# An early buffer for the first two B blocks, and a new order of loads and splits at the hand-over to the first group

### What does this kernel compute?

```python
x = x + ffn0(einsum('bsi,boi->bso', x, weight[itok_B_3_7]))
def lora_add(base, inp, A, B):
    t = einsum('bri,bni->bnr', A[0][lora], inp)
    return base + einsum('bor,bnr->bno', B[0][lora], t) * 0.5
gate = lora_add(einsum('bnh,fh->bnf', x, W_gate), x, A_gate, B_gate)
up   = lora_add(einsum('bnh,fh->bnf', x, W_up), x, A_up, B_up)
act  = silu(gate) * up
down = lora_add(einsum('bnf,hf->bnh', act, W_down), act, A_down, B_down)
x = x + ffn1(down)     # linear + bias + softmax-gated LoRA mix
```

### Which lines change?

B of blocks 0 and 1 of group 0 gets a buffer of its own, `b_first`, which GpSimd loads behind x1 of group 0; to make room, `adapter_at` and `counts` share memory with the mask. GpSimd's loads of `agu` wait for tile 12 instead of the sorted order alone, and the load of `wg_first` waits for tile 16 instead of tile 12. GpSimd no longer loads half of `bst`, and goes on to the rest of w_gate as soon as its first block is split. At the same point SyncE issues A-down and then blocks 2 to 5 of B for all eight sequences, ahead of the first two rows of W2 (before: four sequences of B, W2, A-down). ScalarE and VectorE split B's block 0 and t ahead of w_gate's third block, and take the last tile's evacuation and store last.

```diff
--- before.py
+++ after.py
@@ -161,9 +161,8 @@
         perm = before.place("perm", [1, NSLOT], I32)
         tile_adapter = before.place("tile_adapter", [1, NT], I32)
         mask_down = Z.place("mask_down", [P, 2, DR], F32)
-        adapter_at = Z.place("adapter_at", [1, NA], I32)
-
-        counts = Z.place("counts", [1, 8], I32)
+        adapter_at = before.place("adapter_at", [1, NA], I32)
+        counts = before.place("counts", [1, 8], I32)
         N_USED, N_PAIRS, LAST_TILE, N_STORED, N_SPLIT = range(5)
 
 
@@ -257,6 +256,7 @@
         bias0 = T2.place("bias0", [P, D], F32)
         y3 = T2.at
         xo0 = T2.place("xo0", [P, 2, D], F32)
+        b_first = T2.place("b_first", [P, 2, FO[2]], F32)
 
 
         t_f = Region(nc, Y.at, top).place("t_f", [P, 2, GT], F32)
@@ -315,8 +315,8 @@
         wg_first_loaded = sem("wg_first_loaded")
         wg_rest_loaded = [sem(f"wg_rest_loaded{r}") for r in range(4)]
         wg_hi_ready, wg_lo_ready, wu_tail_ready = sem("wg_hi_ready"), sem("wg_lo_ready"), sem("wu_tail_ready")
-        first_agu_loaded, first_x1_loaded, first_b_loaded = (
-            sem(n) for n in ("first_agu_loaded", "first_x1_loaded", "first_b_loaded"))
+        first_agu_loaded, first_x1_loaded, first_b_loaded, first_bst_loaded = (
+            sem(n) for n in ("first_agu_loaded", "first_x1_loaded", "first_b_loaded", "first_bst_loaded"))
         w2_loaded = [sem(f"w2_loaded{k}") for k in range(2)]
         stage_hi, stage_lo = sem("stage_hi"), sem("stage_lo")
         first_half_hi = sem("first_half_hi")
@@ -570,7 +570,10 @@
             sp.wait_ge(order_ready, 7)
             slots = of_group(0, slot_regs, lora_slot, NC2)
             sp.wait_ge(wg_hi_ready, 1)
-            load_b(0, slots, 0, range(SPT))
+            load_ad_whole(slots)
+            for j in range(GB):
+                sp.dma_start(bst[0][j * R:(j + 1) * R, :, FO[2]:FHC[0]], d["b_gu"][slots[j]][:, :, FO[2]:FHC[0]])\
+                    .then_inc(first_bst_loaded, 16)
             for k in range(WO):
                 sp.wait_ge(w2_stored[k], 16 * ((FB + 2 + WO - 1 - k) // WO))
 
@@ -586,7 +589,6 @@
 
             load_w2(0)
             load_w2(1)
-            load_ad_whole(slots)
             load_b(0, slots, 1)
             slots = of_group(1, slot_regs, lora_slot, NC2)
             at1 = of_group(1, regs, slot_at, NSLOT)
@@ -1125,15 +1127,17 @@
 
             def split_b(g, par, f):
                 h, k = int(f >= FH[0]), (par + f) % 2
-                if f == 0:
-                    if isinstance(g, int) and g == 0:
-                        act.wait_ge(first_b_loaded, 16 * SPT)
-                    act.wait_ge(bst_loaded[0], 16 * GB * g + 16 * SPT)
+                first = isinstance(g, int) and g == 0
+                if first and f in (0, 2):
+                    act.wait_ge((first_b_loaded, first_bst_loaded)[f // 2], 16 * GB)
+                elif f == 0:
+                    act.wait_ge(bst_loaded[0], 16 * GB * g)
                 elif f == FH[0]:
                     act.wait_ge(bst_loaded[1], 16 * GB * (g + 1))
                 wait(act, gu_done, g * FB + f - 1)
                 c0 = FO[f] - FO[h * FH[0]]
-                copy(b_hi[k][:, :, 0:FW[f]], bst[h][:, :, c0:c0 + FW[f]]).then_inc(b_hi_ready, 1)
+                src = b_first if first and f < 2 else bst[h]
+                copy(b_hi[k][:, :, 0:FW[f]], src[:, :, c0:c0 + FW[f]]).then_inc(b_hi_ready, 1)
 
             def split_ad(g, f, first):
                 if f == 0:
@@ -1151,10 +1155,10 @@
             act.wait_ge(order_ready, 7)
             split_agu(0)
             split_wg(1)
+            split_b(0, 0, 0)
+            split_wg(2)
+            split_t(0)
             store_x1(last_tile + 1, 1)
-            split_wg(2)
-            split_b(0, 0, 0)
-            split_t(0)
 
             def post(h, at):
                 if at == 0:
@@ -1560,8 +1564,9 @@
                 h, k = int(f >= FH[0]), (par + f) % 2
                 c0 = FO[f] - FO[h * FH[0]]
                 dve.wait_ge(b_hi_ready, g * FB + f + 1)
+                src = b_first if isinstance(g, int) and g == 0 and f < 2 else bst[h]
                 dve.scalar_tensor_tensor(b_x[k][:, :, 0:FW[f]], b_hi[k][:, :, 0:FW[f]].bitcast(F32), b_sign[:, bass.ds(g, 1)],
-                                         bst[h][:, :, c0:c0 + FW[f]], ALU.mult, ALU.add).then_inc(b_x_ready, 1)
+                                         src[:, :, c0:c0 + FW[f]], ALU.mult, ALU.add).then_inc(b_x_ready, 1)
 
             def split_ad(g, f):
                 dve.wait_ge(ad_hi_ready, g * FB + f + 1)
@@ -1573,11 +1578,11 @@
             split_wg(0)
             split_agu(0)
             split_wg(1)
-            evac_x1(last_tile + 1, 1, last_tile * 8)
             set_mask(0)
             split_b(0, 0, 0)
+            split_t(0, 0)
             split_wg(2)
-            split_t(0, 0)
+            evac_x1(last_tile + 1, 1, last_tile * 8)
             dve.wait_ge(x1_stored[0], last_tile * 8 + 16)
 
             softs = [0]
@@ -1714,9 +1719,10 @@
                     pool.wait_ge(stage_lo, n - 1)
                 pool.dma_start(stage[n % 2][:, :], d["w_up"][:, n, :]).then_inc(stage_loaded[n % 2], 16)
             pool.wait_ge(order_ready, 7)
+            pool.wait_ge(tile_done, 2 * KC + 4)
             for j, lora in enumerate(of_first(lora_slot, NC2)):
                 pool.dma_start(agu[:, j, :], d["a_gu"][lora]).then_inc(first_agu_loaded, 16)
-            pool.wait_ge(tile_done, 2 * KC + 4)
+            pool.wait_ge(tile_done, N_EARLY)
             pool.dma_start(wg_first[:, :, :], d["w_gate"][:, :, 0:WGC]).then_inc(wg_first_loaded, 16)
 
 
@@ -1727,9 +1733,9 @@
                 pool.dma_start(xo[0][rows:rows + SEQ, j // SPT, :], x1_sorted[bass.ds(at * SEQ, SEQ), :]).then_inc(first_x1_loaded, 16)
 
             loras = of_first(lora_slot, NC2)
+            for j in range(GB):
+                pool.dma_start(b_first[j * R:(j + 1) * R, :, :], d["b_gu"][loras[j]][:, :, 0:FO[2]]).then_inc(first_b_loaded, 16)
             pool.wait_ge(wg_hi_ready, 1)
-            for j in range(SPT, GB):
-                pool.dma_start(bst[0][j * R:(j + 1) * R, :, :], d["b_gu"][loras[j]][:, :, 0:FHC[0]]).then_inc(first_b_loaded, 16)
             for r in range(4):
                 dst, src = wg_piece(3 + r)
                 pool.dma_start(wg_raw[:, :, dst], d["w_gate"][:, :, src]).then_inc(wg_rest_loaded[r], 16)
```

### What does the profiler show before the change?

The page is one execution under the profiler, slowest core; times in us unless marked ns, Lnnn a source line. Parts: engine busy times, 40 slices in busy tenths (PEclk is TensorE's granted clock), DMA queues, the critical chain, the costliest instruction groups (busy, mean ns, idle before and its releaser), DMA issues.

```text
span 1122.8 us, 26344 instructions
## 1 busy us (share of the span) xinstructions
PE 1087.5 (97%) x7998; PEld 1047.5 (93%) x7999; DVE 552.6 (49%) x1600; ACT 454.7 (40%) x1266; POOL 16.6 (1%) x33
## 2 busy tenths in 40 slices
PE   6999999959999999999999999999999999999996
PEld 6788778859999999999999999999999999999996
DVE  4556554455645453545454535354536354545443
ACT  4243332344444443534353525353535344434342
POOL 0000011000000000000000000000000000000000
PEclk9899999979999999999999999999999999999998
DMA  8342576473332222322232323222332233232301
GB/s 295 142 137 66 157 246 217 142 209 105 81 86 72 78 73 73 80 73 79 61 88 67 83 62 84 69 77 65 81 75 71 69 82 78 74 76 75 79 25 29
DMA packets 116563, 109.05 MB, mean 97 GB/s; under 512 B 51490, under 2 KB 87586, under 8 KB 115518
## 3 DMA queue, kind: packets, MB, share of 16 engines
q1 hardware_dynamic: 107502, 87.19, 28.6%
q10 hardware_dynamic: 6928, 12.76, 3.1%
q0 software_dynamic: 1984, 7.06, 2.3%
HBM read 86.05 MB, written 20.88 MB: 95 GB/s over the span
## 4 chain that ended last, share of the span: by engine, by line
PE 91%; DMA 3%; SPq 3%; issue 1%; ACT 1%; DVE 1%; DVEq 0%; ACTq 0%
PE bank L800 44%; PE bank L863 25%; PE bank L638 4%; PE bank L639 4%; PE bank L640 4%; PE bank L838 4%; DMA bdn<-in_b_down 1%; PE bank L756 1%; SPq L545 1%; PE bank L897 1%; PE bank L898 1%; DMA xs<-in_x 1%; PE bank L880 1%; DMA bst<-in_b_gu 0%; DMA ad<-in_a_down 0%
## 5 line engine op out<-in xcount | busy, mean ns | idle before, releaser
L1669 DVE TENSOR_TENSOR sg<-sg,bank 128x256 f32<-128x256 f32 (+1 forms) x176 | 73.6, 418 | 263.6 <-ACT sg L1197 263.6
L800 PE MATMUL bank<-xt_hi,wu_hi 128*128 128x256 f32 x704 | 200.2, 284 | 0.0
L800 PE MATMUL bank<-xt_hi,wu_lo 128*128 128x256 f32 x704 | 199.9, 284 | 0.0
L800 PE MATMUL bank<-xt_lo,wu_hi 128*128 128x256 f32 x704 | 199.8, 284 | 0.0
L800 PE MATMUL bank<-xt_hi,wg_hi 128*128 128x256 f32 x704 | 198.8, 282 | 0.2 <-DVE wg_lo L1243 0.2
L800 PE MATMUL bank<-xt_hi,wg_lo 128*128 128x256 f32 x704 | 198.8, 282 | 0.0
L800 PE MATMUL bank<-xt_lo,wg_hi 128*128 128x256 f32 x704 | 198.6, 282 | 0.0
L1197 ACT ACTIVATE sg<-bank 128x256 f32<-128x256 f32 (+1 forms) x176 | 67.3, 382 | 311.9 <-PE bank L838 311.9
L863 PE MATMUL bank<-w_hi,act_hi 128*128 128x274 f32 (+1 forms) x704 | 158.3, 306 | 0.0
L863 PE MATMUL bank<-w_hi,act_lo 128*128 128x274 f32 (+1 forms) x704 | 152.2, 298 | 0.0
L863 PE MATMUL bank<-w_lo,act_hi 128*128 128x274 f32 (+1 forms) x704 | 151.8, 297 | 0.0
(11 more groups left out here) (232 smaller groups left out, 1604.4 us busy)
## 6 DMA issues: line engine op xcount, KB each, us to landing
bst<-in_b_gu SPq DMA_DIRECT2D x124, 92.0 KB, 2.9
bst<-in_b_gu SPq DMA_DIRECT2D x128, 80.0 KB, 2.6
xs<-in_x SPq DMA_DIRECT2D x136, 64.0 KB, 2.1
x_sorted<-x1o ACTq DMA_DIRECT2D x34, 256.0 KB, 2.5
out<-xo SPq DMA_DIRECT2D x124, 64.0 KB, 1.6
xo<-x_sorted SPq DMA_DIRECT2D x120, 64.0 KB, 1.8
agu<-in_a_gu SPq DMA_DIRECT2D x120, 64.0 KB, 1.9
ad<-in_a_down SPq DMA_DIRECT2D x120, 48.0 KB, 1.8
```

Source lines behind the costliest of these rows:

```text
L800: return pe.matmul(dst[:, q * GT:(q + 1) * GT], w[k][:, c, cols], (xt_hi, xt_lo)[m][:, c, :], start=(at == 0), stop=False, skip_group_chec ...
L1669: dve.tensor_tensor(s, s, gu_bank[k][0:FW[f], GT:2 * GT], ALU.mult).then_inc(mul_done, 1)
```

### What were the times without the change?

| what | value |
|---|---|
| time, median of 3 runs | 1121.86 us (1120.6 to 1123.93) |
| the profiled execution's own time | 1124.46 us |
| span of that execution | 1122.8 us |
| TensorE matmuls busy | 1087.5 us (97%) |
| TensorE weight loads busy | 1047.5 us (93%) |
| VectorE busy | 552.6 us (49%) |
| ScalarE busy | 454.7 us (40%) |
| mean granted TensorE clock | 0.986 |
| chain that ended last: TensorE, DMA, SyncE's queue | 91%, 3%, 3% |

### Faster or slower?

The kernel needs nearly the same time, 0.44% less.

The changed kernel takes 1116.47 us (median of 5 runs, 1116.34 to 1118.84) against 1121.86 us (also of 5 runs). The ratio is 0.9956, 95% interval 0.9941 to 0.9971, so 0.44% or 4.9 us less, about half of the 10.5 us that were forecast.

What follows compares the result with a forecast made beforehand. The prediction took the wait for loads after the last tile, through the last B and A-down issues, and the crowded tile loads as bounds: 1121.9 - 6.7 - 3.8 = 1111.4 us, range 1107.5 to 1116.5.

Steps and rivals of the forecast that it cites:

- hand-over: From the last tile's matmuls to block 2 of the first group: loading B and A-down earlier saves 6.7 us.
- tile stage: In the tiles, GpSimd's adapter loads held back until tile 12 leave the crowd beside w_up: 3.8 us saved.
- The first stops: Before block 0's LoRA product the 6.98 us wait falls to about 0.5, with some 1.5 us before block 1.
- That they don't come off whole: Block 2 still waits for A-down, the rest of B and the first W2 row; 6.7 us saved.
- W2's landing: Behind the rest of B on SyncE, W2 lands near 233.5 us; block 2's B is passed near 236.8, against 243.56.
- its way to no gain: Later, closer adapter, w_gate and x1 loads stall tiles some 5 us; W2 keeps block 2 near 242: about 1125 us.
- The slow clock: After the first group, the steady groups keep TensorE full, so the gain lasts; no separate size given.

### Why the forecast gain halved

**Main cause of the outcome.** The gain comes from the hand-over to the first group; the tile stage shows no gain that stands out from its spread between executions. From the last tile matmul to block 3's LoRA product, the changed hand-over took 26.47, 26.22, 25.67 and 26.13 us in one execution each of four kernels that share its order of loads there, and the old hand-over took 30.67 and 31.49 us in two kernels. The means, 26.1 and 31.1, differ by 5.0 us, and the time fell by 0.44% of 1121.86 us, 4.9 us. Measured alone, without the later loads on GpSimd, the hand-over part took 3.0 us off the total (interval 1.5 to 4.6), and the later loads alone took nothing off (ratio 1.0007). The forecast of 1111.4 us had 6.7 us for the hand-over and 3.8 us for the tile stage. Of the 5.6 us by which the gain fell short, 3.8 us are thus the tile stage's by these figures, and the rest is the hand-over's.

**The first stops (right).** It was forecast that the 6.98 us stop before block 0's LoRA product would shrink to about 0.5 us and that block 1 would wait some 1.5 us. Block 0 followed the base products without a listed wait, and block 1 waited 1.89 us.

**That they don't come off whole (right), and how much does (too much).** It was forecast that block 2 would take back part of it, as it waits for A-down, the rest of B and W2's first row, with 6.7 us left. In the profiled execution block 2 started 5.08 us earlier against the last tile matmul (18.86 us instead of 23.94). The mis-sized term is W2's landing, which the forecast gave without a price for the issues ahead of it. It was put at 233.5 on a clock on which the last tile matmul started at 219.62, so 13.9 us after it; it came 15.45 us after it (231.25 less 215.80), and that is the whole miss of 1.6 us: A-down's first issue came when forecast, 1.1 us after that matmul, and from W2 to block 2 it took 3.4 us, forecast 3.3. SyncE took 3.96 us for eight A-down issues and 6.06 us for eight B issues, so 0.76 us for each B issue. The kernel before had already shown that price, four B issues in 3.03 us:

```profile
220.76 3.03 SPq L433 DMA_DIRECT2D bst<-in_b_gu  x4
```

With W2's first rows issued on ScalarE's queue instead, the stop before block 2 fell from 6.41 to 2.67 us, and the hand-over to 23.64 us. That shows that W2's place behind sixteen issues set block 2. With ScalarE's and VectorE's work put back in the old order, block 0 came 1.98 us later and block 2 at the same time (18.88 against 18.86 us): the work on blocks 0 and 1 lies in slack.

The Trainium skill, "Trainium Kernel Development and Optimization", section Key Constraints, says that DMAs issued from the queues of SyncE, ScalarE and GpSimd run on the same 16 DMA engines, and that issuing from several saves only the sequencers' issue time. The runs agree with it. Moved to ScalarE's queue, W2 was issued 6.6 instead of 11.7 us after the last tile matmul, but B's last load then took 5.29 us to land; with one 512 KB piece of w_gate held back as well, B landed in 2.85 us, and later blocks waited 2.77 and 2.02 us for the held piece and the one behind it.

**The tile stage (wrong).** It was forecast that 3.8 us would come from moving the adapters' A loads away from w_up's load, 1.3 us of idle time and 1.3 us of slow clock of them as certain. Beside those loads an x load had taken 7.31 us and TensorE had stopped for 2.76 us. That the two ran together did not make one the cause of the other: with the later loads put alone into the kernel before, the ratio was 1.0007 (0.9994 to 1.0021) and a stop of 2.47 us was still there. With the loads put back to their early place in the changed kernel, the tile stage took 96.94 us, less than the 97.69 to 99.27 us that five kernels with the later loads and all of w_up took, in one execution each. With w_up cut to an eighth, the stops of over 1 us were gone, the busy share of the DMA engines near tile 8 fell from 0.98 to 0.73, and the stage took 95.25 us. So w_up beside the x loads and x1 stores makes the stop, and the adapters' loads are not needed for it.

The later loads also came to lie beside other x loads. In two kernels that have them (the changed kernel with W2 on ScalarE's queue, and with the old order of the splits) TensorE stood still 1.00 and 1.19 us near 174 us, behind x loads of 6.22 and 6.34 us. From the timeline and the chain of waits of the first of them:

```profile
165.51 0.77 POOL L1728 DMA_DIRECT2D wg_first<-in_w_gate  x1 [0.98 <-PE bank L640]
...
174.35 0.49 PE L638 MATMUL bank<-c_hi,xh 128*128 x1 [1.00 <-DVE xl L1249]
```

```profile
166.53 6.22 DMA xs<-in_x
```

In the two kernels with the early loads TensorE was busy for all of 160 to 180 us. A small part of the stall that the forecast named as its way to no gain may thus have appeared. The changed kernel's own execution has no such stop, and no run tests whether the later loads make it.

**The slow clock.** It was forecast that the gain lasts, as the steady groups keep TensorE full. That held: from block 3 to the end seven of the eight profiled kernels took 872.5 to 873.1 us, and the eighth, with w_gate's piece held back, 876.9 us. In between, in the changed kernel, the stop before block 2 is followed by a stretch at the lower clock (busy time by stretch: stretch, us, engines busy (instructions), granted clock, DMA share, GB/s):

```profile
228.20:234.60 6.40, 0.05 (x1) 0.00 (x0) 2.44 (x4) 2.47 (x6) 1.52 (x2) 0.70 0.86 234
234.60:238.30 3.70, 3.64 (x15) 3.67 (x16) 3.15 (x7) 2.78 (x7) 0.00 (x0) 0.50 0.85 210
238.30:242.40 4.10, 4.10 (x27) 4.10 (x26) 2.11 (x7) 2.27 (x4) 0.00 (x0) 0.67 0.66 204
```

TensorE stood still for 6.4 us and then ran 3.7 us at a granted clock of 0.50, the lower level of 1.2 GHz. Block 2 to block 3 took 7.61 us where blocks 3 to 4 took 4.73 us. The forecast left this price as it was in the kernel before, where the same step took 6.73 us. No loss by the change can be read from the two: the old hand-over took 7.96 us there in another execution, and the changed one 6.67 us.

**What stays open.** With the later loads taken out again, the changed kernel had a ratio of 0.9973 (0.9959 to 0.9987), with them 0.9956 (0.9941 to 0.9971). The intervals overlap, and the 0.0017 between them is 1.9 us. Whether the later loads are worth some of that inside the full change isn't settled; alone they showed no gain. The tile stage took 99.45 and 99.27 us in the two kernels with the old hand-over, and 96.94 to 98.90 us in the five with the new one and all of w_up; with one execution of each, this can't be told from chance, so a small effect of the new hand-over's kernel on this stage isn't excluded.

### What carries over to other kernels?

A stop that is removed is worth only the distance to the next wait, so list every load that the next block needs, with its place in the queue, and price each issue from the row of the same kind of load: here eight small loads cost their queue 6.06 us before the next could go. Two transfers that run at the same time as a stall are two suspects, not one cause; take each away in a run of its own (here eight adapter loads of 64 KB, whose move left a stop of 2.47 us, and pieces of 688 KB of w_up, whose cut to an eighth left none over 0.3 us). Where one execution's early stages differ by 3 us without any change, compare stage by stage from a common event, and not spans.

### What was not expected of the hardware?

The landing time of the same 64 KB load of B, issued last of eight, went with its neighbours, in one execution each: 5.29 us with a 512 KB piece of w_gate on the way, 2.85 us with that piece held. And the time to the first tile matmul, with the same instructions in all kernels, ran from 118.11 to 121.47 us; in the stretch from 30 to 60 us the granted clock was 0.89 in the kernel before and 1.00 in the changed one.
